# Ties in the schedule of the recurrent layers: the rank of a piece is the length of its chain plus a table by kind

**Trace summary.** How to read it: one execution, slowest core, us unless ns; L and a number is a source line. 1 busy time by engine, 2 the same in 40 slices (tenths; PEclk the granted TensorE clock), 3 DMA queues, 4 the chain that set the end, 5 groups by cost and what they waited for, 6 DMA issues and landing times.

```text
span 3222.6 us, 37049 instructions
## 1 busy us (share of the span) xinstructions
PE 2945.5 (91%) x14360; PEld 2259.4 (70%) x14360; DVE 1756.5 (55%) x3424; ACT 1223.8 (38%) x2720; POOL 770.7 (24%) x372
## 2 busy tenths in 40 slices
PE   8988989998987899999899998898999998999979
PEld 4533444443443688888788888678888888888868
DVE  1138779387794455546455446445445555546444
ACT  1132222322333344445444344444345344445343
POOL 0026656266463111111111111021111111111101
PEclk9988889999998899999999999899999999999979
DMA  4310011010012001110101110230101110111011
GB/s 185 149 64 26 27 51 40 26 66 27 27 53 104 14 27 40 40 40 30 37 27 40 40 40 32 75 101 18 49 28 39 40 40 16 51 40 33 34 39 64
DMA packets 29630, 154.64 MB, mean 48 GB/s; under 512 B 5312, under 2 KB 10432, under 8 KB 13968
## 3 DMA queue, kind: packets, MB, share of 16 engines
q1 hardware_dynamic: 29456, 152.27, 13.5%
HBM read 150.29 MB, written 1.84 MB: 47 GB/s over the span
## 4 chain that ended last, share of the span: by engine, by line
PE 72%; DVE 14%; ACT 8%; issue 3%; DMA 2%; POOL 2%; SPq 0%; ACTq 0%; DVEq 0%; POOLq 0%
PE ps L1005 13%; PE ps L1099 12%; PE ps L1212 5%; PE ps L1214 5%; PE ps L1213 5%; PE ps L1231 4%; PE ps L1229 4%; PE ps L1230 4%; PE ps L1266 3%; PE ps L1018 3%; ACT w_hi L1308 3%; DVE scratch L1872 2%; DVE buf L1787 2%; PE ps L1253 2%; PE ps L1139 2%
## 5 line engine op out<-in xcount | busy, mean ns | idle before, releaser
L916 POOL TENSOR_TENSOR w_lo<-raw,w_hi 128x2048 fp32r<-128x2048 f32 (+1 forms) x80 | 332.2, 4153 | 1824.1 <-ACT w_hi L1308 1824.1
L1229 PE MATMUL ps<-ctx_hi,w_hi 128*128 128x376 f32 x1024 | 350.2, 342 | 3.3 <-DVE q_lo L1644 2.6
L1230 PE MATMUL ps<-ctx_lo,w_hi 128*128 128x376 f32 x1024 | 346.3, 338 | 0.0
L1231 PE MATMUL ps<-ctx_hi,w_lo 128*128 128x376 f32 x1024 | 345.8, 338 | 0.0
L1212 PE MATMUL ps<-w_hi,ctx_hi 128*128 128x512 f32 (+1 forms) x768 | 308.9, 402 | 9.3 <-DVE ctx_lo L916 5.5
L1939 POOL TENSOR_TENSOR buf<-buf,r 128x896 f32<-128x896 f32 x128 | 270.4, 2114 | 183.0 <-DVE buf L1787 140.4
L1213 PE MATMUL ps<-w_lo,ctx_hi 128*128 128x512 f32 (+1 forms) x768 | 304.5, 396 | 0.0
L1214 PE MATMUL ps<-w_hi,ctx_lo 128*128 128x512 f32 (+1 forms) x768 | 303.8, 396 | 0.0
L1584 ACT ACTIVATE scratch<-ps,soft 112x376 f32<-112x376 f32 x256 | 147.3, 575 | 405.8 <-DVE soft L1868 405.8
L1266 PE MATMUL ps<-pt,v_hi 128*128 128x224 f32 (+1 forms) x768 | 221.6, 323 | 62.7 <-DVE pt L916 62.7
L1787 DVE TENSOR_TENSOR_SCAN buf<-w,ps 128x448 f32<-128x448 f32 x256 | 268.8, 1073 | 13.6 <-PE ps L1179 7.6
(11 more groups left out here) (233 smaller groups left out, 6172.5 us busy)
## 6 DMA issues: line engine op xcount, KB each, us to landing
raw<-weights SPq DMA_DIRECT2D x80, 1024.0 KB, 4.8
plain<-weights SPq DMA_DIRECT2D x40, 1024.0 KB, 4.8
row_raw<-ctxT SPq DMA_DIRECT2D x16, 188.0 KB, 2.4
r<-ctxT SPq DMA_DIRECT2D x3, 752.0 KB, 7.9
k<-ctxT SPq DMA_DIRECT2D x3, 752.0 KB, 10.6
w<-ctxT SPq DMA_DIRECT2D x3, 752.0 KB, 13.1
v<-ctxT SPq DMA_DIRECT2D x3, 752.0 KB, 15.7
x<-xT SPq DMA_DIRECT2D x2, 896.0 KB, 13.7
```

What stands on the lines that cost most here:

```text
L916: return e.tensor_tensor(dst, src, hi.bitcast(F32), ALU.subtract)
L1229: e.matmul(ps[:, bank, 0:SP], hi, ctx_pair[0][:, bb, ct, :], start=ct == 0, stop=False)
L1230: e.matmul(ps[:, bank, 0:SP], hi, ctx_pair[1][:, bb, ct, :], start=False, stop=False)
L1231: m = e.matmul(ps[:, bank, 0:SP], lo, ctx_pair[0][:, bb, ct, :], start=False, stop=ct == CT - 1)
```

**Starting point.**

| what | before |
|---|---|
| median of 3 executions | 3221.26 us (3215.34 to 3224.22) |
| profiled execution, its own time | 3224.38 us |
| its span in the trace | 3222.6 us |
| PE busy | 2945.5 us (91%) |
| DVE, ACT, POOL busy | 1756.5, 1223.8, 770.7 us (55%, 38%, 24%) |
| chain that ended last | PE 72%, DVE 14%, ACT 8%, issue 3%, DMA 2%, POOL 2% |

**Computes.**

```python
xa = _ln(x, ln1_w, ln1_b)
sx = shifted(xa) - xa
t = tanh((xa + sx * maa_x) @ maa_w1)              # hidden
m = einsum('blfd,fdc->blfc', t, maa_w2)           # five mixes: w k v r g
xw, xk, xv, xr, xg = (xa + sx * (maa_j + m_j))
w = exp(-exp(time_decay + tanh(xw @ decay_w1) @ decay_w2))
r, k, v, g = xr @ Wr.T, xk @ Wk.T, xv @ Wv.T, silu(xg @ Wg.T)
# per position, for each of 32 heads: a = k v^T; out = r (u a + s); s = a + w s
y = group_norm(outs) * gn_w + gn_b
x = x + (y * g) @ Wo.T
xc = _ln(x, ln2_w, ln2_b); sxc = shifted(xc) - xc
x = x + sigmoid(xr2 @ fWr.T) * (square(relu(xk2 @ fWk.T)) @ fWv.T)
```

**Modification.** The rank of a piece gets a constant added that depends on its kind alone. Ranks are summed from the end to the front, so that a constant on a kind reaches every earlier piece whose longest chain passes through it, once for each such piece in the chain. Assumed durations, dependencies, banks and the instructions themselves are those of before.

```diff
+URGENT = {"r_gather": -1.9, "w_hi": -16.9, "plain_weights": 2.2, "r_dec": 6.5, "r_normed": -0.3, "r_sq": -3.2,
+          "r_inv": 3.7, "r_hidden": -0.5, "r_mean": -0.2, "r_spread": 3.0, "r_start": -2.6, "r_mix": 0.3,
+          "r_wide": 0.5, "r_gn": -1.1, "r_centred": -2.3, "r_centre": 3.0}
+
+
 def ordered(works):
 
     hop = 0.12
     after_product = 0.3
     for w in reversed(works):
-        w.rank += w.time
+        w.rank += w.time + URGENT.get(w.piece[0], 0.0)
         for a in w.after:
             a.rank = max(a.rank, w.rank + hop)
```

**Estimate beforehand.** PE was taken to bound about 161 to 1060 us, though not alone. A third of 38.1 + 9.5 us of its waits back (16 us), less 4 us, gave 3221 - 12 = 3209 us; range 3182 to 3234 us.

**Effect.** Run time went down by 0.62%.

| what | before | after |
|---|---|---|
| median | 3218.30 us (4 executions) | 3199.24 us (3198.47 to 3201.22, 4 executions) |
| ratio after / before | | 0.9938, 95% interval 0.9926 to 0.9949 |
| span of the profiled execution | 3222.6 us | 3197.8 us |
| PE's first product of the last layer | 1065.4 us | 1039.3 us |
| PE busy from 161 us to there | 795.9 of 904.4 us | 789.7 of 878.3 us |

The change is faster by about 20 us by the medians and by 24.8 us in the two profiled executions. All of it lies in the recurrent stage, which is 26.1 us shorter; what follows it takes 2157.2 us before and 2158.5 us after. Its order is the same in all eight kernels of this document, and in their profiled executions, one of each, it took 2153.6 to 2163.1 us: one execution differs from another by that much without any change, and milestones from single traces are read with that in mind.

What follows compares the result with a forecast made beforehand.

Steps and rivals of the forecast that it cites:

- The time: Whole kernel: 12 us net off 3221 us, giving 3209 us as the likeliest time.
- The side: Whole kernel: faster by over 0.3% at 0.52, within 0.3% at 0.26, slower by over 0.3% at 0.22.
- the reason given: About 161 to 1060 us: the scan's turns begin a little sooner and projections are left over to fill its waits.
- The place of the gain: PE's idle time, about 161 to 1060 us: 38.1 us before spreads, 9.5 us before gathers.
- a term: PE's waits before spreads and gathers: a third of 38.1 + 9.5 us back, 16 us, less 4 us, 12 us net.
- What was said to stay: Last channel mix: 11.5 us of PE waiting before the product of `k` stay, no other half left to fill in.
- The way to the other side: PE stands at spreads put ahead of ready products; waits grow by half, 19 us, giving 3240 us; slower had 0.22.

**Why the prediction was right, and which reason was not.**

**The main cause.** The new order lets the fourth and last scan of the stage begin at 801.0 us instead of 829.1 us, and the stage ends 26.1 us earlier (1039.3 instead of 1065.4 us); what follows is unchanged. Over eight orders of the same instructions the stage's end came 227 to 239 us behind the begin of that scan, while the begin itself ranged over 45 us. The scan waits for two things of its half, the last of four decay products and the first spread of `v`, and both came earlier. Before, the decay came last: the scan's first instruction could have begun at 818.3 us and was released by the decay at 829.1 us, 10.8 us later. With the change whole, but the decay products and their activations alone put back, the scan began at 829.1 us again, held for 30 us, the stage ended at 1056.4 us and the kernel took 3215.4 us, beside 3219.6 us for before in the same comparison and 3199.2 us for the change: some 16 of the 20 us were gone. So the gain needs the early decay. It isn't the whole of it: in two other orders the decay was done at 804 us instead of 829 us while the low part of `v` that the first spread waits for came at 809.7 and 810.7 us, as before (809.8); there the scan began at 816.5 and 816.4 us, and the kernel took 9.9 and 5.7 us less, a half or less of the gain. The rest of the 28.1 us goes with `v`, whose first low part came 14.5 us earlier with the change, at 795.3 us. Why it did isn't isolated.

**The time.** Forecast were 3209 us, 12 us under before, in 3182 to 3234 us; measured were 3199.24 us, 19 to 20 us under before. The side and the range were right, the size was two fifths too small. That the right side came out of the reason given is luck, as shown below.

**The place of the gain, PE's idle time, was right, and a term was mis-sized.** The sum took a third of the 47.6 us of waits before spreads and gathers (16 us) and gave 4 us back. Those two waits fell to 36.5 us, so that term was 11.1 us against the 12 forecast: the spreads' waits gave 15.2 us and the gathers' took 4.1 us. What the sum left out is the rest: PE's other idle time fell by 8.8 us (19.9 in all, 108.5 to 88.6), and PE's busy time for the same matmuls by 6.2 us (795.9 to 789.7). The latter goes with the granted clock: 0.90 over the stage before, 0.91 after. The Trainium skill says in "TensorE: Matmul & The Clock Gate", Part 1, that the array is clocked at 1.2 or 2.4 GHz by how busy it has been; by that rule the same matmuls take less time where the clock is granted more, and the traces agree, 783.7 us busy at 0.91 in the kernel with the late channel mix and 797.2 us at 0.89 in the slowest. That the stage's whole idle time sets it, they don't show: with 99.4 us idle in the kernel with the late channel mix and 98.9 us in the one with the late decay, PE was busy for 783.7 and 796.5 us. The nearness of 11.1 to 12 us says little, since these waits don't measure the gain: with the decay alone put back the spreads waited 19.0 us, less than the 22.9 us of the change, and 4.2 us of the 20 were left.

**What was said to stay did stay.** 11.5 us before the product whose input is tile `k`, in the last channel mix, where no other half is left to fill in: 11.5 us after as well. (The group's 14.2 us hold another wait, elsewhere.)

**The reason given was wrong.** The prediction said that the entries that raise spreads, centres and decay products and lower starts, gathers and group-norm steps let the scan's turns begin sooner, so that projections are left over to fill its waits. The turns did not come sooner. From first to last scan instruction the four scans took 158.6, 166.2, 160.5 and 141.5 us before, 626.8 us in all, and 156.5, 183.1, 159.0 and 144.4 us after, 643.0 us in all; the second and the third end where they did, within 8 us. These seven entries alone gave 9.9 us, half of the gain; another table, in which all seven have the opposite sign and the nine others differ too, gave 9.6 us (ratio 0.9971), and its spreads waited still less, 21.0 us; and with a single one, the starts' -2.6, taken out of the full table, 5.7 us were left. So the entries' worth can't be read one by one: each tips ties that shift what comes later, and what the runs do show to count is what the whole order does to the begin of the last scan. The one part of the reason that the runs bear out is the decay products, and for the last half only, not as something that quickens turns but as a condition for the first.

**The way to the other side** was priced at 3240 us, by spreads put ahead of ready products whose waits grow by half, to 57 us. It did not come. With all signs turned round the kernel took 3237.2 us, near that price, though the spreads' waits grew only to 43.4 us; the fourth scan began 16.8 us later, released by its decay.

**Two further explanations fall short.** That the gain hangs on the channel mix ahead of the fourth half's projections, done 32 us earlier after the change (last addition at 701 instead of 733 us): with that mix alone put back to 728 us the kernel still took 3204.4 us (ratio 0.9946, its interval of 0.9931 to 0.9961 overlaps that of the change), while the third scan ended 30 us sooner. A part of it in the earlier `v` isn't excluded, for the fourth scan began 8.9 us later than with the change. And that the schedule's own planned end tells the time: it said 27.0 us for the change, where the stage gave 26.1 us, but it missed by 17 us with the channel mix put back (4.6 us planned, 21.4 us at the stage's end) and by 13 us with the seven entries alone. It sees the direction of large differences, no more.

**What stays open.** What brings `v` of the fourth half forward (first low part at 795.3 instead of 809.8 us), the larger part of the 28.1 us, was not isolated, and neither was the entry that does it. PE's early lead is no answer by itself: PE idled 16.2 us less than before up to 710 us with the change, and the same 16.2 us less with the decay put back, where most of the gain was lost; with the channel mix put back it was 3.5 us less, and most of the gain stayed. Nor was the decay moved forward alone in the order of before; the two orders with an early decay and an unmoved `v` stand nearest to it, but they differ from it in other things too.

**What to carry to other kernels.**

Where a stage is a row of serial scans with projections as filling, look first at what releases the first instruction of the last scan: a product of one microsecond of work, queued behind large ones, can hold it, and the wait that the profile puts down to it is far smaller than what it costs (2.4 us against some 16 us, in the kernel with the decay put back), since other small pieces fill the time before it. Look at every input of that instruction, not only at the one that came last: with the decay early and `v` unmoved, half of the gain or less was there. A busy PE in that pause is no proof that nothing is lost: it uses up the filling that is missing later. A table of tie-breaks is one draw among many orders; read its gain from where the milestones of the trace moved, not from the meaning of its entries. That a changed duration would make it a different draw again is to be expected, and wasn't run.

**What the runs showed of the hardware.**

The order alone changes how many activation-table loads ACT does: 49 of them (62.9 us) before, 46 (59.0 us) after, 51 (65.4 us) with the decay late. In the timelines such loads stand right before the decay's exponential (L1489 before) and before the square root of the group norm (L1513). With the decay late, five of them stand before the decay's exponential instead of three. One such load, 1.28 us, stands right on the path to the fourth scan before the change, between ACT's copy of `v` and the last decay's activations. It did not cost more than itself there: ACT's instruction before it ended at 826.46 us, the load began at 826.47 us, and the next activation at 827.77 us, 1.30 us later. The Trainium skill gives 1283 ns for the load and another 1380 ns of drain for every switch ("ScalarE: Activation LUTs", What ACT_TABLE_LOAD costs); the first figure agrees, the second doesn't show between these instructions, and the measurement decides.

The same matmuls of the stage took PE between 783.7 and 797.2 us of busy time in the eight orders, at granted clocks of 0.91 to 0.89.
